# One block over token blocks for the first mixture, with fp16 first matrices and an fp32 second product

### Which function is being tuned?

```python
h = _layernorm(x, axis=-1) * (1 + cb) + sb
x = x + gb * _L0_ffn_ref(h, ...)

def _L0_ffn_ref(x, gate_w, gate_bias, fc1_w, fc2_w, w1, w2, shared_up_w, shared_down_w):
    H, LAT, INTER, E, G, TOPK_G, TOP_K = (256, 128, 128, 32, 4, 2, 8)
    scores = jax.nn.sigmoid(jnp.einsum('th,eh->te', x, gate_w))
    sb = scores + gate_bias
    # the best 2 of 4 groups (by the sum of their 2 best), then the best 8 of the experts in them
    ...
    cw = ...                                   # (T, E): normalized weights * 2.5, 0 where not chosen
    x_lat = x @ fc1_w.T
    h = relu2(jnp.einsum('tl,eil->eti', x_lat, w1))      # relu2(x) = square(relu(x))
    h = h * cw.T[:, :, None]
    y_lat = jnp.einsum('eti,eli->tl', h, w2)
    routed = y_lat @ fc2_w.T
    shared = relu2(x @ shared_up_w.T) @ shared_down_w.T  # inner width 512
    return shared + routed
```

### Which lines change?

Norm, routing, experts, shared part and output of the first mixture become one block that goes over four blocks of 512 tokens. A block has 4 units of the shared part and then 32 expert units. The input matrices, the first matrices of the experts and the output matrices are scaled by 64 and split into two fp16 parts, and so are the normalized tokens, the latent, the shared inner values and the summed latent output. The second matrix of an expert stays whole: one fp32 product per unit takes the place of three fp32r products. The routing rows are stored to DRAM as fp32, and each unit's row is read back by a DMA that spreads it over 128 partitions; GpSimd multiplies the squared relu by it. VectorE takes the square in one instruction from the accumulator and the relu. All 32 experts are loaded at the start and kept. The sum over the experts of a token block stays in one accumulator. The functions `routing_phase`, `pipeline`, `Ffn0Weights`, `experts0_block` and `output0_block` go away. In the program, the h buffers of the two attentions are now allocated apart.

```diff
+E0, GROUP0 = 32, 4
+SHARED0 = 4
+GROUPS0, PER0, TOP0, ROUTE0 = 4, 8, 8, 2.5
+UNITS0 = NB * (SHARED0 + E0)
+W_SCALE = 64.0
...
+def ffn0_phase(nc, a, cw_dram, x, ident, shift_scale, gate_row, stats):
...
+    PER_BLOCK = SHARED0 + E0
+    FB, R, CR, LEAD = 3, 4, 6, 3
+    CW_LEAD = 5
+    CHAIN = 19
+    NORM_STEP, TURN_STEP, LAT_STEP, LOGIT_STEP, ROUTE_STEP, ROWS_STEP = 8, 10, 13, 14, 15, 23
+    ROUTE_PARTS = 7
+    FIRST_ROUTE_STEPS = (-3, -3, -3, -2, -2, -1, -1)
+    OUT_STEP = 2
...
+        up = [w[:, fc1_cols:].rearrange("p (k n) -> p k n", k=KC) for w in in_w]
+        out32 = m.sb("out32", [P, 1 + SHARED0, D])
+        out_w = [m.sb(f"out_{part}", [P, 1 + SHARED0, D], F16) for part in ("hi", "lo")]
+        experts = m.sb("experts", [P, E0, 2, P])
+        w1 = [m.sb(f"w1_{part}", [P, E0, P], F16) for part in ("hi", "lo")]
...
+        ps_h = m.ps("ps_h", [P, FB, QB])
+        ps_y, ps_t, ps_r = m.ps("ps_y", [P, QB]), m.ps("ps_t", [P, QB]), m.ps("ps_r", [P, QB])
+        ps_o = m.ps("ps_o", [P, TPB, D])
...
+            def store_rows(b):
+                sp.wait_ge(rows_ready, b + 1)
+                sp.dma_start(cw_dram[:, tokens(b)], rows[:]).then_inc(rows_stored, 16)
+
+            def load_weight(n):
+                if n >= UNITS0 or is_shared(n):
+                    return
+                i = expert_index(n)
+                b, e = divmod(i, E0)
+                if e == 0:
+                    sp.wait_ge(rows_stored, 16 * (b + 1))
+                if i >= CR:
+                    sp.wait_ge(prod_ready, i - CR + 1)
+                sp.dma_start(cw[:, i % CR], cw_dram[e:e + 1, tokens(b)].broadcast_to([P, QB])).then_inc(cw_loaded[i % CR], 16)
...
+            sp.dma_start(in32[:], a["f0_in"]).then_inc(in_loaded, 16)
+            load_experts(0)
+            sp.dma_start(out32[:].rearrange("p c n -> p (c n)"), a["f0_out"]).then_inc(out_loaded, 16)
+            for g in range(1, E0 // GROUP0):
...
+            for u in range(UNITS0):
+                b = next_block(u, ROWS_STEP + 1)
+                if b is not None:
+                    store_rows(b)
+                load_weight(u + CW_LEAD)
...
+            for n in range(UNITS0):
+                if is_shared(n):
+                    continue
+                i = expert_index(n)
+                pool.wait_ge(cw_loaded[i % CR], 16 * (i // CR + 1))
+                pool.wait_ge(scaled_ready, n + 1)
+                if i >= R:
+                    pool.wait_ge(second_done, i - R + 1)
+                nc.gpsimd.tensor_tensor(prod[:, i % R], scaled[:, n % R], cw[:, i % CR], ALU.mult).then_inc(prod_ready, 1)
...
+            def latent(b):
+                pe.wait_ge(h_ready, KC * (b + 1))
+                pe.wait_ge(h32_ready, KC * (b + 1))
...
+                for k in range(KC):
+                    for wi, hi in THREE:
+                        last = nc.tensor.matmul(ps_t[:], fc1[wi][:, k], h[hi][:, b % 2, k],
+                                                start=(k == 0 and (wi, hi) == (0, 0)), stop=(k == KC - 1 and (wi, hi) == (1, 0)))
+                last.then_inc(lat_filled, 1)
+
+            def first(n):
+                b, j = divmod(n, PER_BLOCK)
+                if n >= FB:
+                    pe.wait_ge(scaled_ready, n - FB + 1)
+                if j < SHARED0:
+                    pe.wait_ge(in_ready, 2)
+                    pe.wait_ge(h_ready, KC * (b + 1))
+                    for k in range(KC):
+                        for wi, hi in THREE:
+                            last = nc.tensor.matmul(ps_h[:, n % FB], up[wi][:, k, j * P:(j + 1) * P], h[hi][:, b % 2, k],
+                                                    start=(k == 0 and (wi, hi) == (0, 0)), stop=(k == KC - 1 and (wi, hi) == (1, 0)))
+                else:
+                    e = j - SHARED0
+                    if b == 0:
+                        pe.wait_ge(w1_ready, e // GROUP0 + 1)
+                    if e == 0:
+                        pe.wait_ge(lat_ready, b + 1)
+                    for wi, li in THREE:
+                        last = nc.tensor.matmul(ps_h[:, n % FB], w1[wi][:, e], lat[li][:, b % 2], start=(wi, li) == (0, 0), stop=(wi, li) == (1, 0))
+                last.then_inc(h_filled, 1)
+
+            def second(n):
+                if is_shared(n):
+                    return
+                i = expert_index(n)
+                b, e = divmod(i, E0)
+                if e == 0 and b:
+                    pe.wait_ge(y_ready, b)
+                pe.wait_ge(e_loaded[e // GROUP0], 16)
+                pe.wait_ge(prod_ready, i + 1)
+                nc.tensor.matmul(ps_y[:], experts[:, e, 1], prod[:, i % R], start=(e == 0), stop=(e == E0 - 1)).then_inc(second_done, 1)
...
+                q = slice(t * P, (t + 1) * P)
+                for c in range(SHARED0 + 1):
+                    for ai, wi in THREE:
+                        act = y[ai][:, q] if c == 0 else inner[ai][:, b % 2, c - 1, q]
+                        last = nc.tensor.matmul(ps_o[:, t], act, out_w[wi][:, c], start=(t % 2 == 0 and c == 0 and (ai, wi) == (0, 0)),
+                                                stop=(t % 2 == 1 and c == SHARED0 and (ai, wi) == (1, 0)))
...
+            for k in range(KC):
+                turn(0, k)
+            logits(0)
+            latent(0)
+            for u in range(-LEAD, UNITS0):
+                if u + LEAD < UNITS0:
+                    first(u + LEAD)
+                if u == 0:
+                    turn_rows(0)
+                for at, step in ((TURN_STEP, lambda b: turn(b, 0)), (TURN_STEP + 1, lambda b: turn(b, 1)), (LAT_STEP, latent),
+                                 (LOGIT_STEP, logits), (ROWS_STEP, turn_rows)):
+                    b = next_block(u, at)
+                    if b is not None:
+                        step(b)
+                for t in range(TPB):
+                    b = past_block(u, OUT_STEP + t)
+                    if b is not None:
+                        output(b, t)
+                if u >= 0:
+                    second(u)
+            for t in range(TPB):
+                output(NB - 1, t)
...
+                cols = slice(0, fc1_cols) if part == 0 else slice(fc1_cols, None)
+                act.wait_ge(in_loaded, 16)
+                nc.scalar.activation(in_w[0][:, cols], in32[:, cols], ACT.Copy, scale=W_SCALE).then_inc(in_hi_ready, 1)
...
+            def rectify(n):
+                act.wait_ge(h_filled, n + 1)
+                if n >= R:
+                    act.wait_ge(scaled_ready, n - R + 1)
+                nc.scalar.activation(relu[:, n % R], ps_h[:, n % FB], ACT.Relu, scale=1.0 / W_SCALE).then_inc(relu_ready, 1)
...
+            def y_leading(b):
+                act.wait_ge(second_done, E0 * (b + 1))
+                if b:
+                    act.wait_ge(out_done, 2 * b)
+                nc.scalar.activation(y[0][:], ps_y[:], ACT.Copy, scale=1.0 / W_SCALE).then_inc(y_hi_ready, 1)
...
+            def scale(n):
+                dve.wait_ge(relu_ready, n + 1)
+                if n >= R:
+                    if is_shared(n - R):
+                        dve.wait_ge(inner_ready, shared_index(n - R) + 1)
+                    else:
+                        dve.wait_ge(prod_ready, expert_index(n - R) + 1)
+                nc.vector.scalar_tensor_tensor(scaled[:, n % R], ps_h[:, n % FB], 0.0, relu[:, n % R], ALU.max, ALU.mult).then_inc(scaled_ready, 1)
...
+            def y_rest(b):
+                dve.wait_ge(y_hi_ready, b + 1)
+                nc.vector.scalar_tensor_tensor(y[1][:], ps_y[:], 1.0 / W_SCALE, y[0][:], ALU.mult, ALU.subtract).then_inc(y_ready, 1)
...
+            for u in range(-LEAD, UNITS0):
+                n = u + LEAD - 1
+                if 0 <= n < UNITS0:
+                    scale(n)
+                if n >= 1 and n <= UNITS0 and is_shared(n - 1):
+                    inner_rest(n - 1)
+                b = past_block(u, 0)
+                if b is not None:
+                    y_rest(b)
...
+                for part, at in enumerate(FIRST_ROUTE_STEPS):
+                    if u == at:
+                        route(0, part)
+                if u == -LEAD:
+                    split_w1(0)
+                if 0 <= u < E0 - GROUP0 and u % GROUP0 == 0:
+                    split_w1(u // GROUP0 + 1)
+                b = next_block(u, NORM_STEP)
+                if b is not None:
+                    normalize(b)
+                for k in range(KC):
...
+                for part in range(ROUTE_PARTS):
+                    b = next_block(u, ROUTE_STEP + part)
+                    if b is not None:
+                        route(b, part)
+            y_rest(NB - 1)
...
-        cw0 = nc.dram_tensor("cw0", (E0 // GROUP0, 2 * GROUP0, T), F16, kind="Internal").ap()
+        cw0 = nc.dram_tensor("cw0", (E0, T), F32, kind="Internal").ap()
...
-                norm_phase(nc, "n1", x, ident, coef[:, 0, 4:8], h_hi, h_lo, w.beside_norm(a), stats)
```

(170 more changed lines are left out.)

573 lines of the change are left out of this document (213 added, 360 removed).

### What did one profiled run look like?

One profiled execution on the slowest core, in us unless ns is written; L12 is line 12 of the kernel. 1 busy time (PEld: TensorE's weight loads), 2 busy tenths in 40 slices (PEclk: granted clock), 3 DMA queues, 4 the chain that ended last, 5 costly groups with the idle time before them and its releaser, 6 DMA issues. The chain is left out here.

```text
span 2822.7 us, 57360 instructions
## 1 busy us (share of the span) xinstructions
PE 2579.4 (91%) x20200; PEld 1649.8 (58%) x20200; DVE 2019.1 (72%) x3770; ACT 1555.6 (55%) x2791; POOL 1077.7 (38%) x1013
## 2 busy tenths in 40 slices
PE   6899999999999999999949999778988898899999
PEld 6577677776777777677735556642222223466665
DVE  5767787677786867777766998547777774775544
ACT  3466666666675666666735666323556466543322
POOL 1345545455554545545626887310010002420000
PEclk7999999999999999999968999876889799999999
DMA  3000000000000000000000000020000000332211
GB/s 105 10 2 7 12 7 11 8 1 12 7 11 8 11 3 7 12 7 11 2 28 21 16 24 1 20 105 1 2 23 24 1 1 24 118 117 68 64 64 50
DMA packets 33472, 72.29 MB, mean 26 GB/s; under 512 B 7257, under 2 KB 11481, under 8 KB 33177
## 3 DMA queue, kind: packets, MB, share of 16 engines
q1 hardware_dynamic: 31960, 67.66, 7.3%
q0 software_dynamic: 1216, 0.79, 0.1%
HBM read 61.55 MB, written 6.68 MB: 24 GB/s over the span
## 5 line engine op out<-in xcount | busy, mean ns | idle before, releaser
L539 POOL TENSOR_TENSOR a_p_lo<-a_p,a_p_hi 128x512 f16<-128x512 f32 (+3 forms) x640 | 650.2, 1023 | 657.7 <-ACT a_p_hi L693 654.6
L768 DVE TENSOR_TENSOR a_s<-a_ps_s,a_neg_rows 128x512 f32<-128x512 f32 (+3 forms) x640 | 386.8, 605 | 150.1 <-PE a_ps_s L613 100.4
L692 ACT ACTIVATE a_p<-a_s 128x512 f32<-128x512 f32 (+3 forms) x640 | 359.9, 562 | 210.1 <-DVE a_s L768 209.3
L1669 DVE TENSOR_REDUCE a_partial<-a_ps_m 128x1 f32<-128x512 f32 (+3 forms) x640 | 349.0, 604 | 103.2 <-PE a_ps_m L1593 61.9
L626 PE MATMUL a_ps_z<-a_v_hi,a_p_hi 128*128 128x129 f16 x2176 | 398.6, 221 | 3.4 <-DVE a_zn L778 3.4
L628 PE MATMUL a_ps_z<-a_v_hi,a_p_lo 128*128 128x129 f16 x2176 | 397.3, 220 | 0.0
L627 PE MATMUL a_ps_z<-a_v_lo,a_p_hi 128*128 128x128 f16 x2176 | 396.7, 219 | 0.0
L1650 ACT ACTIVATE a_p<-a_ps_s 128x1024 f32<-128x1024 f32 (+3 forms) x320 | 268.1, 894 | 222.7 <-PE a_ps_s L1620 221.7
L742 DVE TENSOR_REDUCE a_partial<-a_ps_aux 128x1 f32<-128x512 f32 (+3 forms) x640 | 361.0, 601 | 0.0
L693 ACT ACTIVATE a_p_hi<-a_s 128x512 f16<-128x512 f32 (+3 forms) x640 | 354.0, 553 | 0.0
L626 PEld LDWEIGHTS a_ps_z<-a_v_hi,a_p_hi 128*128 128x128 f16 x2176 | 212.5, 98 | 52.7 <-issue 17.5
(11 more groups left out here) (354 smaller groups left out, 6046.6 us busy)
## 6 DMA issues: line engine op xcount, KB each, us to landing
w_stage<-in_f_chunks SPq DMA_DIRECT2D x25, 384.0 KB, 3.3
f_cw<-cw SPq DMA_DIRECT2D x32, 256.0 KB, 3.2
wa_stage_odd<-in_w_odd SPq DMA_DIRECT2D x10, 640.0 KB, 3.9
w_stage<-in_f_experts SPq DMA_DIRECT2D x8, 512.0 KB, 3.6
f_cw<-cw SPq DMA_DIRECT2D x16, 224.0 KB, 3.0
wa_stage_even<-in_w_even SPq DMA_DIRECT2D x9, 384.0 KB, 3.0
set_wmod<-in_wmod SPq DMA_DIRECT2D x2, 1536.0 KB, 9.1
f_cw<-cw SPq DMA_DIRECT2D x16, 192.0 KB, 2.8
```

Of the source, the lines that this page charges most:

```text
L539: nc.gpsimd.tensor_tensor(p_lo[:, u % PR, c:QB], p32[:, u % EB, c:QB], p_hi[:, u % PR, c:QB], ALU.subtract).then_inc(p_lo_ready, 1)
L692: nc.scalar.activation(p32[:, u % EB, c:QB], s32[:, u % SR, c:QB], ACT.Exp, scale=scale)
L768: nc.vector.tensor_tensor(s32[:, u % SR, c:QB], ps_s[:, u % SB, c:QB], neg_rows[:, h % 2, qb * QB + c:(qb + 1) * QB], ALU.add).then_inc(s_ ...
L1669: nc.vector.tensor_reduce(partial[:, h % 2, h // 2, qt % TPB, kb:kb + 1], ps_m[:, place[step] % AB, 0:max_keys1(qt, kb)], AX_X, ALU.max).t ...
```

### How fast was the old version?

| | us |
|---|---|
| three runs | 2823.86, 2827.41, 2830.79 (median 2827.41) |
| the profiled execution | 2824.43, span 2822.7 |
| TensorE busy | 2579.4 (91% of the span) |
| VectorE busy | 2019.1 (72%) |
| ScalarE busy | 1555.6 (55%) |
| GpSimd busy | 1077.7 (38%) |
| expert product on GpSimd, L1097, 128 times | 214.6 busy, mean 1.700 |

### What happened to the run time?

New time over old: 0.9732, so faster.

The changed kernel takes 2751.12 us (median of four runs, 2749.97 to 2752.97), the kernel before in the same comparison 2826.56 us (2823.86 to 2830.79). The ratio is 0.9732, with a 95% interval from 0.9716 to 0.9749: 75 us faster.

A forecast was written before the change was run, and what follows sets the result against it. TensorE was taken to bound the first mixture's experts. Exposed head 30, four blocks 256, last output and statistics 6 and stalls 8 sum to 300 us instead of 378, a gain of 78: 2749 us, between 2725 and 2785.

The forecast's parts named there:

- the seven products drop to four: Expert units of the first mixture: fewer TensorE products cut a unit from 2.05 us to 1.5 us.
- The sizes of the unit: New expert unit on TensorE: three fp16 products 0.65 us plus one fp32 product about 0.85 us, 1.5 us.
- GpSimd, the mechanism: Expert units: without VectorE's subtraction GpSimd's product stays below 1.5 us; at 1.69 it bounds the unit, some 25 us more.
- The head still exposed: First block's norm and routing, with weight loads, row store and broadcast, stay exposed: an estimated 30 us.
- the middle: Four blocks of experts, shared part and output at 64 us each, 256 us, with later blocks' norm and routing hidden.
- stalls: Small stalls from routing steps on VectorE and at block seams: 8 us.
- the tail: End of the first mixture: last output and statistics, 6 us beyond the blocks' 256 us, which include output at 6.5 each.
- The strongest rival: Expert units: broadcasts or the chain to prod lag, 2.3 us a unit, sum about 385, time 2835 us; slower had chance 0.05.

### Why the prediction's time was right and one of its reasons was not

The prediction said 2749 us, within 2725 to 2785; the kernel took 2751.1. The first mixture was put at 300 us and took 301.3.

**The main cause.** Per expert unit the kernel before ran one product over 8 rows, which spread the routing weights, among six over 128 rows. The change hands that spreading to DMA. Such an 8-row product costs TensorE its own 0.215 us and about 0.3 us more in the seams around it, that is in longer steps between the starts of the products. A kernel with everything changed, plus one 8-row product per unit, took 2801.6 us: two thirds of the 75 us gain were gone (50 us). With the same extra product over 128 rows it took 2769.3 us, so 32 of the 50 us hang on the rows alone. In the old code, widening the row's product from 8 to 128 rows, and leaving the subtraction out, took 2779.9 us, 46 us less than before; with 8 rows of the same type it took 2852.9, of which some 17 us come from a lower clock (last section) and 55 (128 x 0.43) from the longer unit. As for the mechanism, the trace shows that the weight loads of the small product and of the one behind it don't run ahead, but start with their product, after 0.37 and 0.25 us without a load; with 128 rows in all products there was no such pause. In the Trainium skill, the page TensorEngine Tiling (Array Packing), section Key Properties, says that a change of tiling mode drains TensorE. The trace agrees in kind, with steps of 0.31 to 0.43 us instead of 0.22 around the small product; the page gives no price, and whether it is this drain no run here shows.

**The step that failed: "the seven products drop to four".** The prediction took TensorE's busy time in the old expert part, 256 of 262.5 us, for a stream of seven products a unit that four cheaper ones would shorten. TensorE did set the pace: with nothing but VectorE's subtraction left out, the old kernel stayed at 2825.2 us, ratio 0.9999. But the new arithmetic alone, three fp16 products and one fp32 with the 8-row product kept, took 2834.8 us, 8 us more than before, at 2.02 us a unit. The seven old products without a seam take 1.59 us; the new four take 1.51, since the fp32 one alone takes 0.86. By an estimate the old six without the row's product would take 1.36 (six sevenths of 1.59), less than the new four. The seams were inside what was counted as busy, for a product's modelled end overlaps the next one's start. Steps between starts of 0.31 to 0.34 us beside 0.23 stood in the trace of before.

**The sizes of the unit, right.** An fp32 product of 512 columns was estimated at 0.85 us from the set-up's products and takes 0.86; three fp16 products take 0.65. The unit was put at 1.5 us and is 1.506. The Trainium skill, page FP8 and Floating Point Precision, section TensorE Precision Notes, has true FP32 in four passes; 0.86 us is four times the fp16 product's 0.215, so the trace agrees. So a unit's time was right in spite of the wrong reason: the new unit was summed from parts, and only the old one was misread, as seven products in 262.5 / 128 = 2.05 us rather than as seven products and a seam in 1.90.

**GpSimd, the mechanism right, the size not.** The product was expected to run below 1.5 us once VectorE's subtraction was gone, and took 1.31 in the mean, against 1.70 before. With a VectorE subtraction of two SBUF operands put into the changed kernel, it took 2792.3 us, 41 us more, where 25 were estimated: 22 us come from the pace of the unit (1.68 against 1.51 us), the rest from the norm and routing steps, which then found no free time on VectorE. In the Trainium skill, the page SBUF — State Buffer, section SBUF: two separate sides, says that a VectorE operation with two SBUF inputs and a GpSimd operation that reads SBUF lock each other out of a shared port for the whole instruction. The trace agrees that they hold each other up: beside the subtraction GpSimd's product takes 1.69 us and the subtraction 1.16, alone 1.27 and 0.67. It does not show a lock for the whole instruction, since 1.27 and 0.67 one after the other are 1.94 us, and the unit took 1.68. So the gain needed both: the subtraction's removal alone was worth nothing. Running only one of the three second products in the old kernel, with the subtraction kept, left 2820.6 us, since VectorE, busy almost without a pause, then held the units at 1.85 us in the mean, right behind the old 1.93. Only with both limits gone did a unit reach 1.5. No run took the seam alone out of the old kernel, with the subtraction kept.

**Where the 76 us came from.** Between the first and the last of the old expert units' row products lie 245.6 us, 127 steps of 1.934 us in the mean, so 128 units take 247.5; 128 new ones at 1.506 take 192.8, so 54.7 us less. Of these, the difference of 1.934 and 1.59 us is 44 us: 40 of them the seam (1.90 against 1.59), the rest slower units, at the start above all. The difference of 1.59 and 1.506, 11 us, is the row's product (0.23) less what the new arithmetic costs more than the old (0.14). All the rest of the mixture fell from 130.1 to 108.5 us, 21.6 less; most of norm and routing of three of the four blocks, and the output of three, now run among the experts. The forecast's terms came close one by one. The head still exposed takes 35.65 us (30 forecast); the middle 252.5 (257.5 forecast: the blocks' 256 without the last output's 6.5, and 8 for stalls); the tail 13.2 (12.5 forecast: that output, and 6 for its end). That the sum is right to 1.3 us is partly luck: the head is 5.7 us over and the middle 5.0 under, since products of the first block that were counted in the middle run in the head.

**The strongest rival did not come.** The prediction named DMA, 256 KB per unit, or the chain from the first product to the second, as the way to lose. GpSimd waited for these rows 0.8 us in all; the median transfer landed 4.7 us after its issue (3.0 to 9.8), at 131 GB/s in the mean of the stretch. TensorE waited for GpSimd's product 6.3 us in all. The price put on this rival, a sum of about 385 us, was too low by the prediction's own terms: 294 us for the experts and the other 108 us of its sum (300 less 4 x 48) are 402.

### What carries over to other kernels?

Read TensorE by the distance between starts, not by its busy share: a step longer than its neighbours' is a seam, and one thin product among full ones (8 rows among 128) cost 0.3 us beyond its own time, so pad it to 128 rows or give its work to DMA. Before an engine's work is cut, look at the next limit: here VectorE's 1.85 us a unit stood right behind TensorE's 1.93, so leaving out two of the three second products gave 6 us, and leaving out the subtraction gave none; with no subtraction and no 8-row product both limits were gone. A sum that comes out right does not show its reason right; the new arithmetic alone, which had looked like the cause, made the kernel 8 us slower.

### What did the hardware show that was not expected?

The price of the 8-row product is the first. The Trainium skill, page TensorE: Matmul & The Clock Gate, section Why this matters for your kernels, says that a single product over 32 rows takes the time of one over 128. The trace agrees for the record of the product itself, 0.38 us in fp16 with 8 rows as with 128. Among full products the unit around it still grew: 2.02 us with 8 rows against 1.72 with 128 in the new arithmetic, and against 1.59 in the old.

Two of VectorE's operations in the head of the kernel after grew beside long ones of GpSimd. Timeline of VectorE, undisturbed at 1437.73 and then beside GpSimd, and of GpSimd:

```profile
1437.73 0.69 DVE L1194 TENSOR_TENSOR f_h_lo<-f_h,f_h_hi 128x512 f16<-128x512 f32 x1 [0.83 <-ACT f_h_hi L1100]
1439.78 2.75 DVE L1194 TENSOR_TENSOR f_h_lo<-f_h,f_h_hi 128x512 f16<-128x512 f32 x1 [1.35 <-ACT f_h_hi L1100]
...
1439.09 2.88 POOL L950 TENSOR_TENSOR f_out<-f_out,f_gate 128x1280 f32<-128x1280 f32 x1 [4.93 <-DMA f_out<-in_f_out]
```

The same subtraction takes 2.75 us instead of 0.69 and ends within 0.6 us of GpSimd's. It happens once more in the head: beside GpSimd's other operation of 128x1280 (2.61 us from 1459.48), a VectorE operation of 0.68 us in the median takes 2.68. That GpSimd is the cause is read from the times alone. It could be one of the reasons that keep the head at 35.65 us; no run moved those operations, so what it costs stays open.

In the old kernel without the subtraction and with the 8-row product of the other products' type (2852.9 us), 11 of the first expert units took 3.58 us each. Window of that stretch (span, then the busy time of PE, PEld, DVE, ACT and POOL, then the granted clock):

```profile
1500.00:1538.00 38.00, 38.00 (x74) 21.34 (x74) 11.52 (x16) 14.13 (x25) 14.90 (x12) 0.51 0.00 0
```

The granted clock was 0.51, the lower level of 1.2 GHz, in a stretch where TensorE is never idle by the profile, after 72 us of norm and routing with TensorE busy 27 at 0.64. In the kernel before, the same 38 us had 0.87; 11 units at 3.58 us instead of 2.02 cost that kernel some 17 us against the full clock, which is part of why it is slower than the kernel before. Why the clock stayed low there stays open.
